# Keys of the third attention made at another place in four engine orders

## The edit

Only the four texts of orders and banks change; every stage computes what it did. In TensorE's and VectorE's text `ky.all` moves from the first attention to a place behind `ffn.1`. Beside it other stages change places: `linkv.all` goes behind `lin.0` on TensorE and behind `f1.1` on VectorE, `w.0` to `w.2` are spread, `mask1` goes forward on GpSimd, `v1.1` goes ahead of `to.0`, and nearly all banks are new. The diff is cut to the lines with the first attention's end and the linear attention.

```diff
PE_ORDER
-qkv0.v0@7 f.a3@5642 o.a2@1 o.a3@7 p.a4@03 ky.all@6 o.a4@3 kx.2@0 p.a5@25 p.a6@71 tern@32 o.a5@5 o.a6@7 f.a0@6025 kx.3@4 kx.1@0 p.a7@21 kx.0@5 p.a0@23
-o.a7@1 p.a1@62 o.a0@5 o.a1@3 vx.2@6 out0.0@2 out0.1@3 tx.0@6 vx.3@5 qx.00@0 tx.1@1 qx.01@6 s.x1@37 s.x0@02 s.x3@14 vx.0@6 vx.1@7 qx.11@3 p.x1@04
...
-p.x4@45 quant.0@7 p.x7@64 o.x4@0 o.x7@7 tf.0@2 ffn.0@4 outx.1@5 t1.0@6 qkv1.0@5 tq.1@3 quant.1@1 w.0@6 w.1@5 w.2@5 v1.0@2 tf.1@5 tlq.0@7 ffn.1@5
-tlk.0@4 linkv.all@1 lin.0@7625 t1.1@3 qkv1.1@4 lout.0@2 to.0@3 v1.1@2 tp.0@3 tlk.1@1 tlq.1@2 out1.0@4 vy.all@6 lin.1@1702 ty.0@3 qy.0@6 f.y2@0746
+qkv0.v0@5 f.a3@0312 o.a2@4 o.a3@6 p.a4@75 kx.2@4 o.a4@5 p.a5@12 p.a6@06 tern@17 o.a5@2 o.a6@4 f.a0@7516 kx.0@2 kx.1@3 kx.3@1 p.a7@57 p.a0@60 o.a7@1
+p.a1@73 o.a0@1 o.a1@5 vx.2@6 out0.0@4 out0.1@1 tx.0@3 vx.3@4 qx.00@5 tx.1@4 qx.01@3 s.x1@20 s.x0@45 s.x3@61 qx.11@3 vx.0@2 vx.1@5 p.x1@20 p.x0@37
...
+quant.0@1 p.x7@07 o.x4@2 o.x7@4 tf.0@6 ffn.0@2 outx.1@5 t1.0@4 qkv1.0@1 tq.1@0 quant.1@7 v1.0@0 w.0@7 tf.1@6 tlq.0@3 ffn.1@2 ky.all@1 tlk.0@0
+lin.0@2037 linkv.all@4 t1.1@1 qkv1.1@6 lout.0@0 v1.1@1 to.0@6 w.1@0 tp.0@3 tlk.1@2 tlq.1@7 out1.0@5 vy.all@6 lin.1@3470 ty.0@2 qy.0@2 f.y2@7063
+lout.1@4 f.y0@6532 p.y5@17 to.1@4 p.y4@17 tp.1@6 o.y5@5 out1.1@0 o.y4@5 p.y0@24 p.y1@36 ty.1@2 o.y0@7 o.y1@6 qy.1@5 outy.0@2 w.2@7 f.y1@2715 f.y3@6403
...
DVE_ORDER
-n.a5 m.a5 qkv0.r7 s.a6 s.a7 n.a6 m.a6 o.a2 rot.6 ky.all o.a3 rot.7 n.a7 o.a4 ternc o.a5 s.a0 s.a1 m.a7 n.a0 n.a1 o.a6 m.a0 m.a1 o.a7 o.a0 o.a1 out0.0
-nx.0 kx.1 out0.1 kx.3 nx.1 qx.01 s.x1 s.x0 n.x1 s.x3 n.x0 vx.3 vx.1 m.x1 m.x0 n.x3 m.x3 qx.11 s.x2 s.x6 n.x2 m.x2 o.x1 n.x6 m.x6 o.x0 s.x5 s.x4 n.x5
-o.x3 o.x2 n.x4 m.x5 s.x7 m.x4 n.x7 outx.0 nq.0 o.x6 o.x5 m.x7 quant.0 o.x4 o.x7 ffn.0 n1.0 outx.1 nq.1 qkv1.0 quant.1 f1.0 tlq.0 ffn.1 n1.1 linkv.all
-lin.0 qkv1.1 to.0 f1.1 tlq.1 out1.0 ny.0 lin.1 s.y5 s.y4 s.y0 to.1 o.y5 s.y1 out1.1 o.y4 ny.1 o.y0 o.y1 outy.0 s.y3 nz.0 s.y6 s.y7 s.y2 o.y3 mg.0.0
...
+n.a5 qkv0.r7 s.a6 o.a2 m.a5 n.a6 s.a7 o.a3 m.a6 o.a4 rot.6 ternc rot.7 o.a5 n.a7 s.a0 s.a1 m.a7 n.a0 o.a6 m.a0 n.a1 m.a1 kx.1 kx.3 o.a7 o.a0 o.a1
+out0.0 nx.0 out0.1 nx.1 vx.3 qx.01 s.x1 s.x0 n.x1 s.x3 m.x1 n.x0 qx.11 m.x0 vx.1 s.x2 n.x3 s.x6 n.x2 m.x3 m.x2 n.x6 o.x1 s.x5 s.x4 o.x0 m.x6 o.x3 n.x5
+o.x2 s.x7 n.x4 m.x5 n.x7 outx.0 m.x4 o.x6 nq.0 m.x7 o.x5 quant.0 o.x4 o.x7 ffn.0 n1.0 outx.1 nq.1 qkv1.0 quant.1 f1.0 tlq.0 ffn.1 ky.all n1.1 lin.0
+qkv1.1 to.0 f1.1 linkv.all tlq.1 out1.0 ny.0 lin.1 s.y5 s.y4 s.y0 to.1 s.y1 o.y5 out1.1 ny.1 o.y4 o.y0 o.y1 outy.0 s.y3 nz.0 s.y6 s.y7 s.y2 mg.0.0
...
```

More of the change, by code:

```diff
@@ L50 @@
 PE_ORDER = """
-qkv0.r0@5 qkv0.r1@7 qkv0.r2@4 qkv0.r3@3 f.a1@1725 qkv0.r4@4 qkv0.r5@1 qkv0.r6@7 f.a2@6302 qkv0.v1@5 p.a2@63 qkv0.v3@1 qkv0.v2@0 p.a3@62 qkv0.r7@3
-qkv0.v0@7 f.a3@5642 o.a2@1 o.a3@7 p.a4@03 ky.all@6 o.a4@3 kx.2@0 p.a5@25 p.a6@71 tern@32 o.a5@5 o.a6@7 f.a0@6025 kx.3@4 kx.1@0 p.a7@21 kx.0@5 p.a0@23
-o.a7@1 p.a1@62 o.a0@5 o.a1@3 vx.2@6 out0.0@2 out0.1@3 tx.0@6 vx.3@5 qx.00@0 tx.1@1 qx.01@6 s.x1@37 s.x0@02 s.x3@14 vx.0@6 vx.1@7 qx.11@3 p.x1@04
-p.x0@51 s.x2@07 s.x6@42 qx.10@3 o.x1@0 o.x0@4 p.x3@60 p.x2@54 s.x5@71 s.x7@60 s.x4@25 o.x3@3 o.x2@7 p.x6@32 outx.0@7 p.x5@46 o.x6@1 o.x5@2 tq.0@3
@@ L55 @@
-p.x4@45 quant.0@7 p.x7@64 o.x4@0 o.x7@7 tf.0@2 ffn.0@4 outx.1@5 t1.0@6 qkv1.0@5 tq.1@3 quant.1@1 w.0@6 w.1@5 w.2@5 v1.0@2 tf.1@5 tlq.0@7 ffn.1@5
-tlk.0@4 linkv.all@1 lin.0@7625 t1.1@3 qkv1.1@4 lout.0@2 to.0@3 v1.1@2 tp.0@3 tlk.1@1 tlq.1@2 out1.0@4 vy.all@6 lin.1@1702 ty.0@3 qy.0@6 f.y2@0746
-lout.1@2 f.y0@4516 p.y5@37 to.1@2 o.y5@5 tp.1@4 p.y4@07 out1.1@2 p.y0@14 o.y4@2 p.y1@61 ty.1@2 o.y0@4 o.y1@1 qy.1@0 outy.0@2 f.y1@2751 f.y3@4630
-mx.0@5 p.y3@15 mg.0.0@64 o.y3@2 p.y6@35 p.y7@12 mg.0.1@47 o.y6@0 p.y2@25 mt.0.0@1 o.y7@7 o.y2@2 mt.0.1@65 outy.1@7 mda.0@2 md.0 mx.1@7 mg.1.0@60
@@ L59 @@
-mg.1.1@43 mt.1.0@6 mt.1.1@21 mda.1@30 md.1
+qkv0.r0@0 qkv0.r1@7 qkv0.r2@3 qkv0.r3@2 f.a1@0756 qkv0.r4@1 qkv0.r5@3 qkv0.r6@7 f.a2@1025 qkv0.v2@6 p.a2@01 qkv0.v3@3 qkv0.v1@6 p.a3@20 qkv0.r7@7
+qkv0.v0@5 f.a3@0312 o.a2@4 o.a3@6 p.a4@75 kx.2@4 o.a4@5 p.a5@12 p.a6@06 tern@17 o.a5@2 o.a6@4 f.a0@7516 kx.0@2 kx.1@3 kx.3@1 p.a7@57 p.a0@60 o.a7@1
+p.a1@73 o.a0@1 o.a1@5 vx.2@6 out0.0@4 out0.1@1 tx.0@3 vx.3@4 qx.00@5 tx.1@4 qx.01@3 s.x1@20 s.x0@45 s.x3@61 qx.11@3 vx.0@2 vx.1@5 p.x1@20 p.x0@37
+s.x2@54 s.x6@02 qx.10@1 o.x1@6 o.x0@4 p.x3@72 p.x2@60 s.x5@31 s.x4@27 s.x7@05 o.x3@6 o.x2@3 p.x6@12 outx.0@6 p.x5@41 o.x6@5 o.x5@7 tq.0@0 p.x4@53
@@ new lines @@
+quant.0@1 p.x7@07 o.x4@2 o.x7@4 tf.0@6 ffn.0@2 outx.1@5 t1.0@4 qkv1.0@1 tq.1@0 quant.1@7 v1.0@0 w.0@7 tf.1@6 tlq.0@3 ffn.1@2 ky.all@1 tlk.0@0
+lin.0@2037 linkv.all@4 t1.1@1 qkv1.1@6 lout.0@0 v1.1@1 to.0@6 w.1@0 tp.0@3 tlk.1@2 tlq.1@7 out1.0@5 vy.all@6 lin.1@3470 ty.0@2 qy.0@2 f.y2@7063
+lout.1@4 f.y0@6532 p.y5@17 to.1@4 p.y4@17 tp.1@6 o.y5@5 out1.1@0 o.y4@5 p.y0@24 p.y1@36 ty.1@2 o.y0@7 o.y1@6 qy.1@5 outy.0@2 w.2@7 f.y1@2715 f.y3@6403
+mx.0@5 p.y3@15 mg.0.0@46 o.y3@5 p.y6@06 p.y7@23 o.y6@6 mg.0.1@74 p.y2@35 mt.0.0@2 o.y7@3 o.y2@6 mt.0.1@40 outy.1@1 mda.0@3 md.0 mx.1@7 mg.1.0@65
@@ L60 @@
+mg.1.1@43 mt.1.0@1 mt.1.1@37 mda.1@04 md.1
 """
 ACT_ORDER = """
-sines qkv0.r0 qkv0.r1 qkv0.r2 qkv0.r3 s.a2 qkv0.r4 qkv0.r5 s.a3 qkv0.r6 s.a4 p.a2 qkv0.v2 qkv0.v1 s.a5 p.a3 qkv0.r7 qkv0.v3 qkv0.v0 s.a6 p.a4 s.a7
-p.a5 tern p.a6 kx.2 s.a0 s.a1 p.a7 p.a0 kx.0 p.a1 vx.2 tx.0 qx.00 tx.1 s.x1 s.x0 s.x3 p.x1 p.x0 vx.0 s.x2 s.x6 qx.10 p.x3 p.x2 s.x5 s.x4 p.x6 s.x7
-p.x5 tq.0 p.x4 p.x7 tf.0 t1.0 tq.1 elu.0 tf.1 tlk.0 v1.0 t1.1 lout.0 elu.1 v1.1 tp.0 tlk.1 vy.all ty.0 qy.0 s.y5 s.y4 lout.1 p.y5 s.y0 tp.1 p.y4 s.y1
@@ L65 @@
-p.y0 p.y1 ty.1 qy.1 s.y3 mx.0 s.y6 p.y3 mg.0.0 s.y7 p.y6 p.y7 s.y2 mg.0.1 p.y2 mt.0.0 mt.0.1 mx.1 mg.1.0 mg.1.1 mt.1.0 mt.1.1
+sines qkv0.r0 qkv0.r1 qkv0.r2 qkv0.r3 s.a2 qkv0.r4 s.a3 qkv0.r5 s.a4 qkv0.v2 qkv0.r6 p.a2 p.a3 qkv0.v3 s.a5 qkv0.v1 qkv0.v0 qkv0.r7 s.a6 p.a4 kx.2
+tern p.a5 p.a6 s.a7 s.a0 s.a1 p.a7 p.a0 kx.0 p.a1 tx.0 vx.2 qx.00 tx.1 s.x1 s.x0 vx.0 s.x3 p.x1 p.x0 s.x2 s.x6 qx.10 p.x3 p.x2 s.x5 s.x4 s.x7 p.x6
+p.x5 tq.0 p.x4 p.x7 tf.0 t1.0 tq.1 elu.0 v1.0 tf.1 tlk.0 t1.1 lout.0 elu.1 tp.0 tlk.1 ty.0 v1.1 vy.all qy.0 s.y5 s.y4 lout.1 p.y5 s.y0 tp.1 p.y4 s.y1
@@ L66 @@
+p.y0 p.y1 ty.1 qy.1 s.y3 mx.0 s.y6 p.y3 mg.0.0 s.y7 p.y6 s.y2 p.y7 mg.0.1 p.y2 mt.0.0 mt.0.1 mx.1 mg.1.0 mg.1.1 mt.1.0 mt.1.1
 """
 DVE_ORDER = """
-qkv0.r0 qkv0.r1 rot.0 rot.1 qkv0.r2 s.a2 rot.2 s.a3 qkv0.r3 rot.3 qkv0.r4 rot.4 n.a2 qkv0.r5 n.a3 m.a2 s.a4 m.a3 s.a5 n.a4 qkv0.r6 rot.5 m.a4 tern
-n.a5 m.a5 qkv0.r7 s.a6 s.a7 n.a6 m.a6 o.a2 rot.6 ky.all o.a3 rot.7 n.a7 o.a4 ternc o.a5 s.a0 s.a1 m.a7 n.a0 n.a1 o.a6 m.a0 m.a1 o.a7 o.a0 o.a1 out0.0
-nx.0 kx.1 out0.1 kx.3 nx.1 qx.01 s.x1 s.x0 n.x1 s.x3 n.x0 vx.3 vx.1 m.x1 m.x0 n.x3 m.x3 qx.11 s.x2 s.x6 n.x2 m.x2 o.x1 n.x6 m.x6 o.x0 s.x5 s.x4 n.x5
@@ L71 @@
-o.x3 o.x2 n.x4 m.x5 s.x7 m.x4 n.x7 outx.0 nq.0 o.x6 o.x5 m.x7 quant.0 o.x4 o.x7 ffn.0 n1.0 outx.1 nq.1 qkv1.0 quant.1 f1.0 tlq.0 ffn.1 n1.1 linkv.all
-lin.0 qkv1.1 to.0 f1.1 tlq.1 out1.0 ny.0 lin.1 s.y5 s.y4 s.y0 to.1 o.y5 s.y1 out1.1 o.y4 ny.1 o.y0 o.y1 outy.0 s.y3 nz.0 s.y6 s.y7 s.y2 o.y3 mg.0.0
-o.y6 mg.0.1 o.y7 o.y2 mt.0.1 outy.1 nz.1 md.0 mg.1.0 mg.1.1 mz.0 mt.1.1 md.1 mz.1
+qkv0.r0 rot.0 qkv0.r1 rot.1 qkv0.r2 qkv0.r3 s.a2 s.a3 rot.2 n.a2 m.a2 rot.3 qkv0.r4 rot.4 qkv0.r5 s.a4 n.a3 s.a5 qkv0.r6 rot.5 n.a4 m.a3 tern m.a4
@@ L74 @@
+o.y3 mg.0.1 o.y6 o.y7 o.y2 mt.0.1 outy.1 nz.1 md.0 mg.1.0 mg.1.1 mt.1.1 md.1 mz.0 mz.1
 """
 POOL_ORDER = """
-qkv0.r0 qkv0.r1 qkv0.r2 qkv0.r3 qkv0.r4 qkv0.r5 n.a2 qkv0.r6 n.a3 n.a4 n.a5 tern n.a6 qkv0.r7 n.a7 n.a0 n.a1 out0.0 out0.1 n.x1 n.x0 xb.0 n.x3 n.x2
-xb.1 n.x6 n.x5 n.x4 outx.0 n.x7 ffn.0 outx.1 ffn.1 out1.0 xby.0 mask1 out1.1 outy.0 xby.1 outy.1 md.0 md.1
+qkv0.r0 qkv0.r1 qkv0.r2 qkv0.r3 qkv0.r4 n.a2 n.a3 qkv0.r5 n.a4 qkv0.r6 qkv0.r7 n.a5 n.a6 tern mask1 n.a7 n.a0 n.a1 out0.0 xb.0 out0.1 n.x1 n.x0 n.x3
@@ L78 @@
+n.x2 n.x6 n.x5 n.x4 outx.0 n.x7 xb.1 ffn.0 outx.1 ffn.1 out1.0 xby.0 out1.1 outy.0 xby.1 outy.1 md.0 md.1
 """
```

## What the kernel has to compute

```python
x = _layernorm(x + _L0_attn_ref(x, ...))          # att0, "a": windowed softmax attention
x = _layernorm(x + _L0_xattn_ref(x, ctx, ctx, ...))  # attx, "x": softmax attention on the context
x = _layernorm(x + _L0_ffn_ref(x, L0_ffn_weight))    # quant, ffn: 4-bit tokens times a ternary weight
x = _layernorm(x + _L1_attn_ref(x, ...))          # qkv1, lin, lout: linear attention
x = _layernorm(x + _L1_xattn_ref(x, ctx, ctx, ...))  # atty, "y": softmax attention on the context
x = _layernorm(x + _L1_ffn_ref(x, w1, w3, w2))       # mg, mt, md: experts

def _L1_xattn_ref(query, key, value, pad_mask, subsq_mask, Wq, bq, Wk, bk, Wv, bv):
    ...
    k = (key @ Wk.T + bk).reshape(n, t, H, d).transpose(0, 2, 1, 3)   # stage "ky": key is the context
```

## The kernel as it stood

| | |
|---|---|
| time, median of 3 runs | 195.68 us (194.8 to 196.16) |
| time of the profiled execution | 195.11 us |
| its span on the slowest core (8 cores: 190.7 to 193.2) | 193.2 us |
| mean granted TensorE clock, dies 0 and 1 | 0.987, 0.989 |
| TensorE busy | 172.7 us, 89% |
| VectorE busy | 117.7 us, 61% |
| ScalarE busy | 93.4 us, 48% |
| GpSimd busy | 55.5 us, 29% |
| chain that ended last | PE 63%, DVE 13%, ACT 9%, issue 5%, DMA 4%, POOL 3% |

### Its profile

One profiled execution on the slowest core, in us unless ns is written; L12 is line 12 of the kernel. 1 busy time (PEld: TensorE's weight loads), 2 busy tenths in 40 slices (PEclk: granted clock), 3 DMA queues, 4 the chain that ended last, 5 costly groups with the idle time before them and its releaser, 6 DMA issues.

```text
span 193.2 us, 4312 instructions; the slowest of 8 cores (190.7 to 193.2 us)
## 1 busy us (share of the span) xinstructions
PE 172.7 (89%) x1568; PEld 129.1 (67%) x1568; DVE 117.7 (61%) x372; ACT 93.4 (48%) x274; POOL 55.5 (29%) x83
## 2 busy tenths in 40 slices
PE   7979999999999999999999879589688959996990
PEld 7868778877867795888888737346357725662460
DVE  0076899794730629985757558786586388264242
ACT  2125658763851027787965013223279639930110
POOL 5063781661410112837444020100700120003001
PEclk9999999999999999999999999999999999998797
DMA  5899999999300059002930039924106994039200
GB/s 136 227 300 353 323 332 313 346 325 317 146 0 0 0 165 284 19 3 64 258 144 0 3 84 268 309 99 126 42 3 173 259 291 190 3 114 259 108 31 27
DMA packets 8613, 31.13 MB, mean 161 GB/s; under 512 B 912, under 2 KB 2320, under 8 KB 7952
## 3 DMA queue, kind: packets, MB, share of 16 engines
q1 hardware_dynamic: 8592, 30.85, 52.0%
HBM read 30.59 MB, written 0.26 MB: 160 GB/s over the span
## 4 chain that ended last, share of the span: by engine, by line
PE 63%; DVE 13%; ACT 9%; issue 5%; DMA 4%; POOL 3%; SPq 1%; POOLq 0%; DVEq 0%; ACTq 0%
PE bank L1093 28%; PE bank L1232 8%; PE bank L1376 6%; DMA w_area<-in_wqkv 4%; PE bank L1100 3%; PE bank L1261 3%; PE bank L1190 3%; ACT p_area L734 3%; ACT p_area L736 3%; PE bank L1210 2%; PE bank L1255 2%; PE bank L1247 2%; POOL rstd L657 2%; PE bank L1411 2%; DVE p_area L924 2%
## 5 line engine op out<-in xcount | busy, mean ns | idle before, releaser
L627 POOL TENSOR_SCALAR p_area<-p_area,rowinv 128x128 f32<-128x128 f32 (+1 forms) x32 | 25.4, 805 | 29.7 <-DVE rowinv L936 29.7
L656 POOL TENSOR_SCALAR var_e<-mv 128x1 f32<-128x1 f32 x12 | 2.7, 223 | 89.1 <-DVE mv L846 78.0
L747 ACT ACTIVATE pt_area<-bank 128x512 f32<-128x512 f32 (+1 forms) x48 | 23.8, 559 | 6.8 <-PE bank L1232 6.6
L1093 PE MATMUL bank<-xT,w_area 128*128 128x256 f32 (+1 forms) x128 | 23.3, 336 | 1.1 <-DMA w_area<-in_wqkv 1.1
L1232 PE MATMUL bank<-ident_s,p_area 128*128 128x128 f32 x176 | 23.2, 276 | 0.6 <-DVE negmax L924 0.3
L1093 PEld LDWEIGHTS bank<-xT,w_area 128*128 128x128 f32 x128 | 20.1, 196 | 4.8 <-issue 1.6
L1232 PEld LDWEIGHTS bank<-ident_s,p_area 128*128 128x128 f32 x176 | 19.5, 141 | 4.3 <-issue 1.7
L732 ACT ACTIVATE p_area<-p_area,negmax 128x128 f32<-128x128 f32 (+1 forms) x32 | 14.1, 444 | 7.3 <-DVE negmax L924 7.3
L734 ACT ACTIVATE p_area<-bank,negmax 128x256 f32<-128x256 f32 x32 | 14.7, 488 | 4.5 <-DVE negmax L909 4.5
L736 ACT ACTIVATE p_area<-p_area,negmax 128x256 f32<-128x256 f32 x32 | 13.5, 502 | 5.3 <-DVE negmax L924 5.3
L672 ACT ACTIVATE xT<-bank 128x256 f32<-128x256 f32 x10 | 3.8, 384 | 24.8 <-PE bank L1100 24.7
(11 more groups left out here) (164 smaller groups left out, 341.0 us busy)
## 6 DMA issues: line engine op xcount, KB each, us to landing
w_area<-in_w SPq DMA_DIRECT2D x9, 704.0 KB, 8.1
w_area<-in_w SPq DMA_DIRECT2D x6, 768.0 KB, 10.4
lin_area<-in_w SPq DMA_DIRECT2D x5, 704.0 KB, 10.4
w_area<-in_wqkv SPq DMA_DIRECT2D x8, 256.0 KB, 7.9
qk_area<-in_w SPq DMA_DIRECT2D x2, 704.0 KB, 12.4
w_area<-in_wqkv SPq DMA_DIRECT2D x2, 512.0 KB, 10.0
w_area<-in_wk SPq DMA_DIRECT2D x1, 1024.0 KB, 13.5
w_area<-in_wv SPq DMA_DIRECT2D x1, 1024.0 KB, 16.1
```

The source lines that it names most:

```text
L627: last = nc.gpsimd.tensor_scalar(p_ring[:, p, i, 0, 0:keys], p_ring[:, p, i, 0, 0:keys], rowinv[:, c, i, 0:1], None, ALU.mult)
L747: nc.scalar.activation(pt[:, slot, i, 0:cols], b[:, 0:cols], ACT.Copy).then_inc(done, 1)
L1093: last = mm(out, lhsT, rhs, start=(i == 0), stop=(i == len(pairs) - 1))
```

## Expected

TensorE was taken to set the pace where the keys stood; 1.8 us saved there less 1.3 us, the larger delay in the new place, gives a 0.5 us gain: 195.2 us, range 193.3 to 197.1 us.

## On the chip

Change in run time: -0.54%.

The changed kernel takes 194.92 us (median of 20 runs), the one before 195.83 us beside it (20 runs). The ratio is 0.9946, with a 95% interval from 0.9921 to 0.9972: a gain of 1.06 us, between 0.55 and 1.55 us. On a second chip the ratio was 0.9927 (0.9874 to 0.9979). Medians take in disturbed executions and ratios leave them out; where too few others were left, medians alone are given.

The account below looks back on a forecast made before the run.

Parts of the forecast that it names:

- The keys take about 1.8 us off the path where they stood: First attention: TensorE never idles there, so removing the keys' eight products (1.89 us, pipelined) brings everything behind forward about 1.8 us.
- the counter-case that the prediction named: First attention: keys covered the next pair's softmax; TensorE waits for VectorE, 1.8 us return as idle, 1.3 us remain: 197.0 us.
- The new place costs 1.3 us: Linear attention, second tile: TensorE's and VectorE's delays overlap, so only the larger counts, 1.3 us.
- TensorE's delay: Linear attention: with the keys ahead of the second tile's turn, it ends at 125.7 us, 1.3 us behind the earlier 124.46 us.
- VectorE's delay: Linear attention: four key operations need 2.1 us inside a 1.21 us wait for GpSimd, so normalising starts about 0.9 us later.
- The other moves are neutral: Elsewhere: fillers w.1, w.2 and v1.1 go into waits, linkv's VectorE part behind f1.1, banks change without visible wait; no gain or loss.

## Review

### Why the prediction was right, and where it was not

The prediction gave 195.2 us, a gain of 0.5 us, most likely within 1% of before. 194.92 us was measured, a gain of 1.06 us (0.55 to 1.55): the direction and the band were right, the forecast gain was half of the measured one. The direction is in part luck. The prediction priced the keys' move and nothing else, and with the keys alone moved the kernel gained 0.58 us in the first attention and lost 1.10 us in the linear attention.

**The main cause of the gain** is that TensorE, which sets the pace in the first attention, is relieved of the keys' products there and still finds work at every moment. From the third score product to the first output product it takes 23.59 us in place of 25.33 us, 1.74 us less, with no wait. In the linear attention, where the keys went, 0.7 us of this is paid back. With the keys put back into the first attention of the changed kernel, the path from the third scores to the end was 1.70 us longer, 0.6 us of it a wait that their place on VectorE made. So of the 1.41 us that this path gained, about 1.1 us is the keys' move and 0.3 us the other new orders, by subtraction.

**"The keys take about 1.8 us off the path where they stood": the size was right, the condition was missing.** It assumed that everything behind simply comes forward. With the keys alone moved, the stretch fell by only 0.58 us, because TensorE then waited 1.26 us for ScalarE's copy of transposed probabilities; the rest of the kernel lost more than that. With the weight product kx.2 put in the keys' place, the wait moved to the ternary transposes (0.97 us, behind VectorE's copy o.a4) and the kernel took 1.0022 of before. Only with o.a4 also ahead of a rotation that waits for GpSimd did the stretch take 23.38 us, without a wait. The changed kernel has both moves. So the counter-case that the prediction named, that the keys covered the softmax and TensorE would wait, describes a real mechanism, which the neighbouring moves disarmed.

**"The new place costs 1.3 us": this is the mis-sized term.** It was 0.76 us to the normalising of the second tile (3.70 to 4.46 us behind the ternary product), and 0.70 us as far as the next tile's. The prediction had TensorE turn the second tile 1.3 us later, since the keys' whole 1.8 us go ahead of linkv and lin.0 (two products of the linear attention), and VectorE normalise it 0.9 us later, and let the larger delay count.

- With the keys moved alone TensorE's delay was near this: the turn came 5.29 us behind the ternary product in place of 4.16 us, 1.13 us later, with no wait for the normalising.
- In the changed kernel the turn came 4.92 us behind it, 0.76 us later. The 0.37 us between the two kernels are a shorter wait for ScalarE: 0.84 us ahead of linkv with the keys moved alone, 0.91 us ahead of lin.0 with linkv moved behind it, 0.52 us in the changed kernel, where ScalarE makes one of the two copies that they wait for four microseconds ahead of the other. The traces show this; no run moved that copy alone. From the turn to the next tile's normalising the kernel with the keys moved alone and the changed one take the same 11.15 us, so the other moves there, v1.1's product into a wait of 0.80 us for ScalarE among them, gained nothing together.
- VectorE's delay was 0.53 us in place of 0.9. The four operations overlap and take 1.90 us together, not the 2.1 us of their sum, as their starts in the old place show too (40.0 to 41.4 us). The other 0.23 us of the 0.76 lie ahead of them: VectorE ends the statistics later behind the ternary product.

**"The other moves are neutral": this step failed.** Besides the moves that made the keys' time pay, and the copy on ScalarE, the stretch from the first output product to the second ternary product is 0.56 us shorter. Kernels that kept the old orders there took 61.2 to 61.3 us on undisturbed cores, those with the new ones 60.6 us, with the keys in either place; it is the orders, and no single move was tried. The start, on the other hand, only shifted: the first scores come 0.72 us later behind the rope table, and the step behind them is 0.59 us shorter.

**1.06 us measured and 1.41 us on the path** are no contradiction. The path is that of an undisturbed core from the third scores to the end, 0.1 us goes back ahead of the third scores, and the interval of the measured gain reaches to 1.55 us. In the profiled execution some is lost again on five of eight cores late in the kernel, where TensorE stands still for 0.5 to 1.6 us while it makes the last scores (below), and on some cores the clock falls for a while, in either kernel. The slowest core of eight counts, so such losses weigh on the measured time; they were seen, and no run isolated them.

### What to carry to other kernels

On an engine that never idles, work taken out pays in full only if its neighbours can close up: look for what the work covered (here a copy on ScalarE, then a copy on VectorE that held a bank) and put something else there. A wait that vanished in one row came back one stage later under another engine's name here, so judge a move by a stretch between two fixed stages, on cores of the same clock, before reading it from the time of the slowest core. When one stage moves, ask for each bank that it takes whose emptying now stands ahead of the next user: one shared bank cost 0.6 us here.

### What the runs showed of the hardware

**Two engines at one memory.** A rotation on VectorE that adds two tiles from SBUF takes 0.69 us, but 1.67 us when it starts while GpSimd multiplies two tiles. Changed kernel, core 1, VectorE, then GpSimd:

```profile
10.46 0.69 DVE L877 TENSOR_TENSOR t_area<-bank,lin_area 128x512 f32<-128x512 f32 x1 [9.47 <-ACT t_area L698]
11.86 1.67 DVE L884 TENSOR_TENSOR qk_area<-t_area 128x512 f32<-128x512 f32 x1 [0.71 <-POOL t_area L619]
```

```profile
10.47 2.51 POOL L619 TENSOR_TENSOR t_area<-t_area,lin_area 128x512 f32<-128x512 f32 x2 [6.95 <-ACT t_area L698]
```

The VectorE product at 10.46 us, one of whose inputs is in PSUM, ran beside GpSimd at its usual 0.69 us. However far into GpSimd's second product the rotation began, it ended 0.55 us behind that product's end, on all eight cores before (1.29 to 1.67 us long) and on all eight of the changed kernel (1.67 us). On two cores of later runs it began 0.3 us ahead of the product; there it took 0.69 us, and the product 1.49 and 1.54 us in place of 1.27 us. The Trainium skill, "SBUF — State Buffer", section "Who interferes with whom", states that a VectorE instruction with two SBUF inputs contends with a GpSimd instruction that reads SBUF, and that the order of issue decides which of the two is held up; the traces agree, with 1.67 us against 0.69 us for the later rotation, and 1.49 to 1.54 us against 1.27 us for the later product.

**A pause of TensorE with nothing to wait for.** In the changed kernel's profile the sixteen score products at 154 us take 3.10 us on core 1, and 2.00 us on core 0, at a granted clock of 1.00 on both. The weight loads of core 1 and of core 0:

```profile
154.25 0.30 PEld L1201 LDWEIGHTS bank<-km,xq 32*128 32x128 f32 x4 [0.76 <-DVE r L857]
155.36 0.73 PEld L1201 LDWEIGHTS bank<-km,xq 32*128 32x128 f32 x10 [0.82 <-issue]
```

```profile
153.96 0.32 PEld L1201 LDWEIGHTS bank<-km,xq 32*128 32x128 f32 x8 [0.76 <-DVE r L857]
154.50 0.21 PEld L1201 LDWEIGHTS bank<-km,xq 32*128 32x128 f32 x4 [0.22 <-issue]
```

On the five cores with such a pause, a packet of the instruction queue (16 KB) appears between 152 and 154 us, when the DMA engines are busy with an expert's weights (98% in the six microseconds from 153 us on core 1); on the three others it does not, nor on any core before. The DMA view of core 1 from 153 us to 159 us:

```profile
q1 hardware_dynamic: 359, 1.81, 97.9%
q8 instruction: 1, 0.02, 1.0%
```

The later that packet starts, the longer the pause. In the profiles of the changed kernel, of its repeat and of the one with the first rotation put back, the sixteen products take 1.65 us more than 2.00 us where the packet starts 0.8 us ahead of the first of them, 1.10 us more at 1.2 to 1.4 us, 0.28 to 0.83 us more at 1.6 to 2.1 us, and no more on the ten cores where it starts 2.3 us or more ahead. That TensorE waits for its own instructions there is the likely reading; no run tried it.

**The clock of single cores.** The slowest core of the changed kernel's profile lost 1.67 us between two normalisings, nz.0 and nz.1 (18.87 us, against 17.20 us on core 0). Its windows have, behind the busy time and instructions of PE, PEld, VectorE, ScalarE and GpSimd, the granted clock, the DMA share and GB/s; 0.50 is the lower of the two levels, 1.2 GHz:

```profile
160.00:162.00 2.00, 1.87 (x16) 1.26 (x20) 2.00 (x13) 2.00 (x7) 0.00 (x0) 0.79 0.88 363
162.00:164.00 2.00, 2.00 (x19) 0.60 (x12) 1.48 (x10) 0.90 (x2) 0.00 (x0) 0.50 0.03 12
164.00:166.00 2.00, 2.00 (x33) 0.80 (x25) 0.79 (x2) 1.99 (x5) 0.00 (x0) 0.85 0.00 0
```

Ahead of the fall TensorE had been busy for only 0.67 of the two microseconds from 158 us. An earlier fall (0.50 between 138 and 140 us) cost the same core 0.93 us, and the pause at the scores 1.03 us. Together these are the 3.64 us that it takes longer than core 0 from ny.0 to mz.1 (57.14 against 53.50 us), and why the profile's slowest core does not show the gain.
